# The intermediate s turned through HBM and VectorE instead of TensorE, with conv2, Gram and output groups moved

### What does this kernel compute?

```
# x: 16 x 256 x 128 x 128 float32; K = 64; n = 128*128 pixels
r    = lrelu(bn0(w0 x))                  # conv 1x1, 256 -> 64
s    = lrelu(bn2(w2 lrelu(bn1(w1 r)))) + r
Vt   = s / (1e-6 + sum_n |s|)            # K x n per image
inv  = inverse(Vt Vt^T)                  # K x K
pf   = (inv Vt) x^T                      # K x 256
out  = Vt^T pf                           # 256 x n per image
```

### What was edited?

- s is written to HBM by a transfer that ScalarE issues (`send_s`), read back in four transfers that GpSimd issues (`fetch_s`), in which partitions and blocks change places, and turned by a 32 x 32 transpose on VectorE. TensorE's turning and VectorE's copy from PSUM are gone.
- The sum is written over the third activation's output in `s_all`; the columns of s keep another order.
- conv2 stands first in a turn and writes to `out_ps`; the Gram product of a turn runs in two halves, the second one turn later than the first.
- Three output groups instead of two stand in the last turn, and ten in all ahead of the second inverse; the next 19 are spread between its steps.

```diff
...
 LOADS = 16 * SPACED
-EARLY = 6
+EARLY = 10
+AMID = 19
 PAIRS = 3
...
     OWN = GROUPS // B
-    INVERSE_TURN = STEPS + 2
+    INVERSE_TURN, INVERSE_PLACE = STEPS + 2, 4
+    BLOCKS_OF_S = K // SIDE
     assert J == CT * SPACED
...
         turned = sb("turned", [P, 2, CHUNKS, GW])
+        s_quads = sb("s_quads", [P, HALVES, BLOCKS_OF_S, HALF])
+        s_moved = nc.dram_tensor("s_moved", [T, P, QUADS, HALF], F32, kind="Internal").ap()
         r = sb("r", [P, 2, COLS])
         o1 = sb("o1", [P, COLS])
-        o2 = sb("o2", [P, COLS])
         s_all = sb("s_all", [P, T, COLS])
...
-            n = (turn - INVERSE_TURN) * PER_TURN + place
+            n = (turn - INVERSE_TURN) * PER_TURN + place - INVERSE_PLACE
             return n if 0 <= n < len(INVERSE) else None
...
         def pair_of(n):
-            return (0, 0, 1, 1, 1, 2)[n] if n < EARLY else n % PAIRS
+            return (0, 2, 0)[n] if n < 3 else (n + 1) % PAIRS
...
-        assert inverse_at(T - 1, 0) is None
+        assert inverse_at(T - 1, 0) == len(INVERSE) - 1
...
                                     ).then_inc(root_ready, 1)
-            for b in range(B):
+            def fetch_s(t):
+                pool.wait_ge(s_sent[t % 2], 16 * (t // 2 + 1))
+                wait(pool, s_transposed, t)
+                for i in range(QUADS):
+                    pool.dma_start(s_quads[i * SIDE:(i + 1) * SIDE].rearrange("p c k n -> p (c k) n"),
+                                   s_moved[t, :, i].rearrange("(g k) n -> k g n", k=SIDE)
+                                   ).then_inc(s_placed, 16)
+            def root_rows(b):
                 pool.wait_ge(rows_summed, b + 1)
...
                                         ).then_inc(rows_rooted, 1)
+            for t in range(T):
+                if t == INVERSE_TURN:
+                    root_rows(0)
+                fetch_s(t)
+            root_rows(1)
...
                 wait(pe, o1_ready, t)
-                wait(pe, o2_ready, t - 1)
                 for k in range(SPACED):
...
             def conv2(t):
                 pe.wait_ge(o1_ready, t + 1)
-                if t + 1 < T:
-                    pe.wait_ge(r_ready, t + 2)
+                wait(pe, o2_ready, t)
+                if t == T - 1:
+                    pe.wait_ge(out_evac["act"], 3)
                 for h, c in ((0, 0), (1, 1), (0, 1), (1, 0)):
                     own = slice(h * K, (h + 1) * K)
-                    mm = nc.tensor.matmul(conv_ps[c * K:(c + 1) * K, 2 + h, :], w12[own, 1],
+                    mm = nc.tensor.matmul(out_ps[c * K:(c + 1) * K, h, :], w12[own, 1],
                                           o1[own, c * CH:(c + 1) * CH], start=True, stop=True)
...
-            def turn_s(t):
-                pe.wait_ge(s_ready, t + 1)
-                wait(pe, s_evac, t)
-                if t == T - 2:
-                    pe.wait_ge(out_evac["act"], 2)
-                for q in range(PER_HALF):
-                    mm = nc.tensor.transpose(out_ps[:, q // 4, (q % 4) * P:(q % 4 + 1) * P],
-                                             s_all[:, t, q * P:(q + 1) * P], ident[:])
-                mm.then_inc(s_turned, 1)
             def gram_of(t, qs):
                 first, last = t % STEPS == 0, t % STEPS == STEPS - 1
                 if qs[0] == 0:
-                    pe.wait_ge(s_evac, t + 1)
+                    pe.wait_ge(s_transposed, t + 1)
                     pe.wait_ge(xt_ready, PIECES * t + PIECES // 2)
...
                     for c in range(HALVES):
+                        m = c * PER_HALF + q
                         mm = nc.tensor.matmul(gram_ps[c * K:(c + 1) * K, 0:GW],
-                                              turned[:, t % 2, c * PER_HALF + q, C:GW],
-                                              turned[:, t % 2, c * PER_HALF + q, :],
+                                              turned[:, t % 2, m, C:GW], turned[:, t % 2, m, :],
                                               start=(first and q == 0), stop=(last and q == PER_HALF - 1))
-                if qs[-1] == PER_HALF - 1:
+                if qs[-1] in (PER_HALF // 2 - 1, PER_HALF - 1):
                     mm.then_inc(gram_done, 1)
...
                 if j % (HALVES * STEPS) == 0 and ct == 0:
+                    pe.wait_ge(s_ready, STEPS * (b + 1))
                     pe.wait_ge(proj_ready, HALVES * (b + 1))
-                if group_before(n) is None:
-                    pe.wait_ge(*((s_evac, T - 2), (o1_ready, T), (o2_ready, T))[pair_of(n)])
+                if n in (0, 5):
+                    pe.wait_ge(o2_ready, T - 1 + (n == 5))
+                elif n == 1:
+                    pe.wait_ge(r_ready, T)
+                elif n == 3:
+                    pe.wait_ge(o1_ready, T)
                 else:
                     pe.wait_ge(out_evac[taken_by(group_before(n))], taken_until(group_before(n)))
-                if n == EARLY:
-                    pe.wait_ge(s_evac, T)
                 pair = bank_pair(n)
-                by_quad = s_all[:, first:first + HALVES].rearrange("p h (m i a) -> p i h m a", i=QUADS, a=SIDE)
+                by_quad = s_all[:, first:first + HALVES].rearrange("p h (i n) -> p i h n", i=QUADS)
                 for c in range(HALVES):
...
             for turn in range(T):
-                last, old = step_at(turn, 1), step_at(turn, 2)
+                last, old, older = step_at(turn, 1), step_at(turn, 2), step_at(turn, 3)
...
+                if last is not None:
+                    conv2(last)
+                place(0)
                 conv0(turn)
-                place(0)
+                place(1)
                 if turn == T - 1:
                     output(0)
-                if old is not None:
-                    gram_of(old, range(0, 2))
-                place(1)
-                if old is not None:
-                    gram_of(old, range(2, 4))
+                if older is not None:
+                    gram_of(older, range(4, 6))
                 place(2)
-                if turn == 0:
-                    pe.wait_ge(w12_loaded, 16 * HALVES)
-                if last is not None:
-                    conv2(last)
-                conv1(turn)
+                if older is not None:
+                    gram_of(older, range(6, 8))
                 place(3)
...
                     output(1)
+                if turn == 0:
+                    pe.wait_ge(w12_loaded, 16 * HALVES)
+                conv1(turn)
+                place(4)
+                if turn == T - 1:
+                    output(2)
                 if old is not None:
-                    gram_of(old, range(4, 6))
-                place(4)
-                if old is not None:
-                    gram_of(old, range(6, 8))
+                    gram_of(old, range(0, 4))
                 place(5)
-                if last is not None:
-                    turn_s(last)
             conv2(T - 1)
-            output(2)
+            output(3)
+            gram_of(T - 3, range(4, 8))
+            output(4)
             gram_of(T - 2, range(0, 4))
-            output(3)
-            turn_s(T - 1)
+            output(5)
             gram_of(T - 2, range(4, 8))
-            output(4)
-            output(5)
-            gram_of(T - 1, range(0, 8))
-            output(EARLY)
+            output(6)
+            output(7)
+            gram_of(T - 1, range(0, 4))
+            output(8)
+            gram_of(T - 1, range(4, 8))
+            output(9)
             for n in range(len(INVERSE)):
                 inverse(1, n)
-                if EARLY + 1 + n < OWN:
-                    output(EARLY + 1 + n)
-            for n in range(OWN, GROUPS):
+                if n < AMID:
+                    output(EARLY + n)
+            for n in range(EARLY + AMID, GROUPS):
                 output(n)
...
                 nc.scalar.activation(
-                    r[:, t % 2].rearrange("p (m i a) -> p i m a", i=QUADS, a=SIDE),
-                    conv_ps[:, :, 0:HALF].rearrange("p i (m a) -> p i m a", a=SIDE), ACT.Prelu,
+                    r[:, t % 2].rearrange("p (i n) -> p i n", i=QUADS), conv_ps[:, :, 0:HALF], ACT.Prelu,
                     bias=bn_bias[:, 0:1], scale=bn_scale[:, 0:1], alpha=SLOPE).then_inc(r_ready, 1)
...
                 act.wait_ge(conv2_done, t + 1)
-                wait(act, s_ready, t)
-                nc.scalar.activation(o2[:], conv_ps[:, 2:4, :].rearrange("p c n -> p (c n)"), ACT.Prelu,
+                nc.scalar.activation(s_all[:, t], out_ps[:].rearrange("p c n -> p (c n)"), ACT.Prelu,
                                      bias=bn_bias[:, 2:3], scale=bn_scale[:, 2:3], alpha=SLOPE
...
+            def send_s(t):
+                act.wait_ge(s_ready, t + 1)
+                act.dma_start(s_moved[t].rearrange("p i n -> p (i n)"), s_all[:, t]).then_inc(s_sent[t % 2], 16)
             for turn in range(T):
                 last = step_at(turn, 1)
+                if last is not None:
+                    leaky2(last)
+                if turn == 1:
```

(70 more changed lines are left out.)

### Where does the old version spend its time?

How to read it: one execution, slowest core, us unless ns; L and a number is a source line. 1 busy time by engine, 2 the same in 40 slices (tenths; PEclk the granted TensorE clock), 3 DMA queues, 4 the chain that set the end, 5 groups by cost and what they waited for, 6 DMA issues and landing times.

```text
span 313.9 us, 7483 instructions; the slowest of 8 cores (304.6 to 313.9 us)
## 1 busy us (share of the span) xinstructions
PE 265.5 (85%) x3372; PEld 137.3 (44%) x3372; DVE 159.5 (51%) x235; ACT 123.9 (39%) x130; POOL 2.7 (1%) x10
## 2 busy tenths in 40 slices
PE   0455988999999699999998999999999988766660
PEld 0333563654664436557556475344333333222220
DVE  0441771746754707587887667564333313534341
ACT  1035242444245033443432424563376665323331
POOL 1000000000000000000000000000000000000000
PEclk9999997999999879999999999999999997999996
DMA  6999196355575470707437070033499997999997
GB/s 144 322 309 317 32 252 154 130 179 197 165 248 146 147 269 2 268 4 269 132 140 267 13 262 2 2 137 134 167 388 354 346 346 274 389 356 354 356 356 329
DMA packets 22543, 67.92 MB, mean 216 GB/s; under 512 B 1776, under 2 KB 1904, under 8 KB 18416
## 3 DMA queue, kind: packets, MB, share of 16 engines
q1 hardware_dynamic: 22016, 67.12, 62.9%
q10 hardware_dynamic: 496, 0.34, 0.4%
HBM read 33.89 MB, written 33.55 MB: 215 GB/s over the span
## 4 chain that ended last, share of the span: by engine, by line
PE 66%; DMA 20%; DVE 5%; issue 3%; SPq 2%; ACT 2%; DVEq 0%; ACTq 0%
PE gram_ps L302 24%; PE conv_ps L256 17%; DMA out_steps<-out_s 16%; PE conv_ps L277 5%; PE out_ps L287 5%; DMA xs<-x_steps 5%; PE conv_ps L353 5%; PE conv_ps L267 4%; PE out_ps L353 2%; DVE out_s L529 2%; SPq L200 2%; PE inv_ps L322 1%; DVE turned L509 1%; ACT out_s L454 1%; PE inv_ps L315 0%
## 5 line engine op out<-in xcount | busy, mean ns | idle before, releaser
L302 PE MATMUL gram_ps<-turned 128*64 128x320 f32 x512 | 80.4, 451 | 2.1 <-issue 2.1
L256 PE MATMUL conv_ps<-xs,w0T 32*64 32x256 f32 x2048 | 63.6, 389 | 18.2 <-DMA w0T<-w_t 11.9
L509 DVE STREAM_TRANSPOSE turned<-xs 128x1024 f32<-128x1024 f32 x64 | 75.1, 1216 | 3.8 <-DMA xs<-x_steps 3.7
L256 PEld LDWEIGHTS conv_ps<-xs,w0T 32*64 32x64 f32 x2048 | 47.4, 136 | 29.9 <-issue 20.1
L353 PE MATMUL conv_ps<-s_all,proj 64*128 64x512 f32 x168 | 45.8, 637 | 10.5 <-ACT out_s L454 8.9
L302 PEld LDWEIGHTS gram_ps<-turned 128*64 128x64 f32 x512 | 36.3, 140 | 38.6 <-issue 17.6
L426 ACT ACTIVATE r<-conv_ps,bn_bias,bn_scale 128x1024 f32<-128x1024 f32 x16 | 19.3, 1206 | 79.5 <-PE conv_ps L256 79.5
L454 ACT ACTIVATE out_s<-conv_ps 128x1024 f32<-128x1024 f32 x32 | 32.4, 1023 | 33.7 <-DMA out_steps<-out_s 22.6
L516 DVE TENSOR_TENSOR s_all<-r,o 128x1024 f32<-128x1024 f32 x16 | 19.5, 1219 | 44.0 <-ACT o L440 44.0
L440 ACT ACTIVATE o<-conv_ps,bn_bias,bn_scale 128x1024 f32<-128x1024 f32 x16 | 19.3, 1205 | 41.0 <-PE conv_ps L277 41.0
L520 DVE COPY turned<-out_ps 128x1024 f32<-128x1024 f32 x16 | 19.6, 1225 | 22.5 <-PE out_ps L287 22.5
(11 more groups left out here) (62 smaller groups left out, 99.6 us busy)
## 6 DMA issues: line engine op xcount, KB each, us to landing
xs<-x_steps SPq DMA_DIRECT2D x64, 512.0 KB, 7.0
out_steps<-out_s SPq DMA_DIRECT2D x32, 1024.0 KB, 6.8
w0T<-w_t ACTq DMA_DIRECT2D x4, 64.0 KB, 8.0
w<-w_t ACTq DMA_DIRECT2D x2, 32.0 KB, 7.2
vecs<-vec_cols ACTq DMA_DIRECT2D x1, 7.5 KB, 6.6
```

The source lines that it names most:

```text
L256: mm = nc.tensor.matmul(conv_ps[c * K:(c + 1) * K, i, 0:HALF], w0T[own, k, ct], xs[own, t % X_SLOTS, ct, k, c * HALF:(c + 1) * HALF], star ...
L302: mm = nc.tensor.matmul(gram_ps[c * K:(c + 1) * K, 0:GW], turned[:, t % 2, c * PER_HALF + q, C:GW], turned[:, t % 2, c * PER_HALF + q, :], ...
L509: nc.vector.transpose(turned[:, t % 2, own, 0:C].rearrange("p m (j b) -> p m j b", b=SIDE), xs[:, t % X_SLOTS].rearrange("p ct k (m a) -> ...
```

### How fast was the old version?

| | |
|---|---|
| time, median of 3 runs | 314.02 us (313.28 to 315.68) |
| the profiled execution's own time, span of its slowest core | 313.9 us |
| busy of that span | PE 265.5, PEld 137.3, DVE 159.5, ACT 123.9, POOL 2.7 us |
| spans of the eight cores | 304.6 to 313.9 us |
| DMA | 67.92 MB, mean 216 GB/s |

### What did the forecast say?

TensorE's turn of 11.15 us, then the circle through the trip of s (turns of 11 to 12.5 us), was taken as the bound up to the last convolution, stores at the end: 314 + 0 - 4.5 + 1 = 310.5, predicted 310 us, range 299 to 323.

### Faster or slower?

Slower: a run takes 18.9% more time than it did.

The changed kernel takes 371.4 us (median of 4 runs, 369.3 to 374.2) against 313.65 us: a ratio of 1.189, 95% interval 1.179 to 1.199. It is 58 us slower. Executions in which a die shows a lower granted clock run some per cent longer, so where the medians of one comparison mix them the undisturbed runs are given.

A forecast was written before the change was run, and what follows sets the result against it.

The forecast's parts named there:

- TensorE's turns lose the 1.02 us of the eight transposes: Turns up to the last convolution of x: eight transposes of s gone, 1.02 of 11.15 us; 12 us over some twelve turns.
- the forecast for a hidden trip, 302 us: Whole kernel: if the round trip of s through HBM is hidden, 302 us; faster by over 1% had chance 0.5.
- the forecast's own 4.5 us of gain at the end: End of the kernel: 3 us from one more store under way before the second inverse, 1.5 us from a shallower dip.
- A transpose on VectorE costs what the copy cost: VectorE, each turn: a transpose of 1.2 us for as much data replaces the copy of 1.22 us.
- The circle: Each turn: VectorE transpose, sum, send, fetch, transpose again; a turn can't be shorter than the round trip plus about 2.5 us.
- For both ways I take 9 to 10 us: Round trip of s, 512 KB each way beside x loads: taken as 9 to 10 us, making turns of 11 to 12.5 us.
- The bounds that the trace of before gave, 3.2 to 14 us: Round trip, both ways: each at least 1.6 us at 322 GB/s, at most about 7.0 us, an x transfer behind three others.
- the strongest way to the slower side: Round trip 11 us beside x loads, turns 13, over 15 us more, less 4 at the end: about 324; slower 0.28.
- Mostly eaten: Up to the last convolution: the trip mostly eats the 1.02 us saved per turn; -4 to +6 us, likeliest about 0.
- The added bytes as a limit of their own: DMA, each turn: traffic rises from 2.1 to 3.15 MB, 311 GB/s over 10.13 us, where loads reach 322 at best.
- The last Gram waits for a last round trip, +1 us: Ahead of the second inverse: the last Gram product waits for a last trip beside the first stores, +1 us.
- One more store ahead of the inverse (-3 us) and a shallower dip (-1.5 us): Second inverse: about one more 1.05 MB store under way by its start, 3 us; fewer groups inside fill the dip, 1.5 us.

### Why was the prediction wrong?

The forecast was 310 us in a range of 299 to 323; the kernel took 371.4, against 313.65 before. The main cause of the 58 us is a latency on the path, once a turn: VectorE's transpose of s waits for a trip to HBM and back, the next turn's sum stands behind that transpose on VectorE, and the next trip can only start with that sum. With all transfers still made but waited for by nobody the kernel took 317.0 us; as changed it takes 371.4. 54 us are the wait. The other two parts of the difference nearly cancel: with no transfers of s at all, and VectorE turning s straight out of SBUF, the kernel took 303.7 us, 10 less than before, and the unwaited transfers cost 13.

- **TensorE's turns lose the 1.02 us of the eight transposes: right, and nearly of that size.** With no transfers of s the turn was 10.3 us instead of 11.15, and the kernel took 303.7 us against 313.6. That the forecast for a hidden trip, 302 us, came so near is in part luck: it left out the forecast's own 4.5 us of gain at the end, which didn't come either.
- **A transpose on VectorE costs what the copy cost: right.** 1242 ns against 1225.
- **The circle, "a turn can't be shorter than the round trip plus about 2.5 us": right.** The chain of the changed kernel shows it piece for piece, transpose 1.25 and sum 1.12 us, and TensorE isn't in it. A trip of 15.3 us and these two give the turn of 17.7.
- **"For both ways I take 9 to 10 us": the step that failed.** In the chain nine of eleven trips take 13.3 to 15.6 us, mostly 2.6 to 3.0 us out, 0.3 us until GpSimd starts, 1.6 us to issue the first three of four reads, and 9 to 11 us from the last issue to landing; two near the end take 10.5 and 10.1. The turns were therefore up to 18.0 us long instead of 11 to 12.5. Ten of them took 160 us, 48 more than ten of 11.15, and the last conv0 came 45 us later, where I had said -4 to +6. The bounds that the trace of before gave, 3.2 to 14 us, held seven of the eleven trips; I took 9 to 10 between them, and the strongest way to the slower side stopped at 11 us. The write mostly goes out when x loads are idle and is short; the read is issued just when the next 2 MB of x are (from 98.59 and from 97.66 us in one turn), on the same engines. With those loads cut from 512 to 32 KB each the median time from a read's issue to its landing fell from 7.2 to 3.6 us, and the turns to 10.6 to 12.7 us, as long as the circle held them: the x loads double the read.
- **"Mostly eaten", -4 to +6 us: this doesn't follow from the forecast's own trip.** A trip of 9 to 10 us and 2.5 us make turns of 11.5 to 12.5, not from 11 on, and twelve of them are 4 to 16 us longer than twelve of 11.15. For a trip of 11 us the same sum gives 28 us, where "over 15" was said, and for the upper bound of 14 us it gives 64. Priced so, a slowdown like the measured one lay within the forecast's own bounds, and its range of 299 to 323 us was too narrow.
- **The added bytes as a limit of their own (311 GB/s wanted, 322 at best): real, but the smaller part.** The unwaited trip costs 13 us over no trip, with x loads that land 11.3 us after their issue and DMA engines that are 89% busy at 263 GB/s, below the 322 of the forecast. In the changed kernel this limit isn't met: DMA moves 176 to 201 GB/s in a long turn, because all wait for the trip.
- **"The last Gram waits for a last round trip, +1 us": mis-sized.** It was 14 us from send to landing (254.84 to 268.83), beside the first output stores, and the second inverse began 40.1 us after the last conv0 instead of 29.5. With no transfers of s it began 32.2 us after, so 8 of these 10.6 us are the last trip and 2.7 the moved work.
- **One more store ahead of the inverse (-3 us) and a shallower dip (-1.5 us): the store came, its gain and the shallower dip didn't.** From the start of the second inverse to the end DMA has 29.4 MB to move instead of 30.5, one store less, and yet this takes 90.4 us in the changed kernel and 90.6 with no transfers of s, as before (90.6). The earlier groups are paid back inside the inverse: only 19 groups stand between its 27 steps, so its last steps run with nothing for the stores to take. In the changed kernel TensorE has no output product between 304.53 and 310.51 us:

```profile
304.53 0.20 PE inv_ps L334
...
310.51 1.15 PE out_ps L367
```

Before, that hole was 2.7 us:

```profile
258.37 0.27 PE inv_ps L331 x2
...
261.04 2.08 PE conv_ps L353 x4
```

DMA dipped to 274 GB/s in its slice then and dips to 199 now. That the hole gives back exactly the store's gain is read from the traces and wasn't tested alone.

Breaking the circle in one place isn't enough. With the sum put ahead of the transpose the kernel took 354.9 us, and with the send ahead of the turn's first activation as well 354.7: in both, a circle of 28.1 us over two turns was left, through the Gram product: with the sum first, conv0 stands behind it on TensorE and the next send behind conv0's activation; with the send moved too, VectorE's transposes of x wait for it and the next sum stands behind them.

The Trainium skill, DMA: Bandwidth & Descriptors, section "Anatomy of one DMA — SWDGE (gpsimd) path", gives a transfer issued by GpSimd about 2.0 us plus its bytes over 436,000 per us. By that, 512 KB take an estimated 3.2 us and 128 KB 2.3 us. The median of the write, which ScalarE issues, is 3.0 us and near it; each of the four reads takes 3.6 us with small x loads, above it, and 7.2 us beside full x loads, three times as much, so here the measurement decides. The section "Issuing engines are not separate DMA queues" of the same page says that transfers of all issuing engines run and interleave on the same 16 DMA engines; the fall from 7.2 to 3.6 us agrees.

### What carries over to other kernels?

Before work is sent off an engine through memory, follow the path from one trip's issue to the next one's: if it closes through any engine's program order or a buffer's release, the turn is at least the trip, however few bytes it moves. Take the trip at the latency it has beside the kernel's own loads, which here queued on the same DMA engines just when it returned, and not at that of an idle chip; and price the turn at both ends of that latency's range. A swap of two statements shortens only one circle; look for the next, over two turns, before expecting more from it.

### What did the runs show of the hardware?

- A 512 KB write of s landed after 3.0 us (median) in the changed kernel, where it mostly goes out while the x loads are idle (ahead of the send at 95.34 us DMA moves nothing for 2 us), and after 6.4 us with the sum ahead of the transpose and 7.7 us with the send ahead of the first activation as well, where it goes out beside them.
- GpSimd is busy 0.55 us for each transfer that it issues, so with four of them 1.6 us stand on the path before the last one starts.
- Waits of TensorE also cost clock. In one turn of the changed kernel, after 2.8 us without a matmul, the Gram product began at a granted clock of 0.50, the lower level of 1.2 GHz, and took 3.97 us for sixteen matmuls; half a turn later, at full clock, sixteen took 2.37. The windows around the wait, with a Gram product at full clock in the first and the beginning of the one behind the wait in the second; in the 2.4 us that follow the clock is 0.63 (us; busy us and instructions of each engine; then PEclk, DMA share, GB/s):

```profile
104.10:106.50 2.40, 2.39 (x18) 0.91 (x16) 0.00 (x0) 1.21 (x1) 0.00 (x0) 1.00 1.04 255
110.50:112.00 1.50, 1.50 (x6) 0.76 (x8) 1.50 (x2) 0.00 (x0) 0.00 (x0) 0.50 0.00 0
```

  The mean clock of the cores fell from 0.97 to 0.99 before to 0.89 to 0.92 with the change. TensorE isn't in the one-turn circle, so most of that should be hidden there; no run shows it apart. The Trainium skill, TensorE: Matmul & The Clock Gate, section "What's actually happening", names 1.2 GHz as the level of an idle engine and 2.4 GHz as that of a busy one; the 0.50 behind the wait and the 1.00 ahead of it agree.
